# Two waits instead of one for the four expert products of an iteration

### What does this kernel compute?

```python
h = x @ Wm + bm
t = h.reshape(bs * L_ * H, HD)                      # H = 8 heads of HD = 32
w = softmax(t @ expert_emb)                         # E = 16 experts
topw, topi = top_k(w, 2)
hmid = gelu(einsum('td,edi->tei', t, W1) + b1)      # I = 128, all experts computed
eo = einsum('tei,eio->teo', hmid, W2) + b2
out = (take_along_axis(eo, topi[:, :, None], 1) * topw[:, :, None]).sum(1)
x = x + out.reshape(bs, L_, d) @ Wo + bo
```

### What does the change do?

`up_e(v)` had one wait ahead of its four products, for Gelu 2v - 2 (the count 2v - 1). Now the first two products wait for Gelu 2v - 3 and the last two for Gelu 2v - 2: each pair waits for the Gelu that last read the set that it writes. Products, banks and order stay.

```diff
                     def up_e(v):
 
                         e, k = v // KD, v % KD
-                        if v >= 1:
-                            pe.wait_ge(sem["hmid_ready"], at(turn, "hmid_ready", max(2 * v - 1, 1)))
                         for j in range(4):
+                            if j % 2 == 0 and 2 * v + j // 2 >= UP_SETS:
+                                pe.wait_ge(sem["hmid_ready"], at(turn, "hmid_ready", 2 * v + j // 2 - UP_SETS + 1))
                             rows = slice(32 * j, 32 * j + 32)
                             bank = 2 * ((2 * v + j // 2) % UP_SETS) + j % 2
                             ins = pe.matmul(ps[:, bank, :], w_e1[rows, e, :], tT[rows, k, :], start=True, stop=True)
```

### Where does the old version spend its time?

One profiled execution on the slowest core, in us unless ns is written; L12 is line 12 of the kernel. 1 busy time (PEld: TensorE's weight loads), 2 busy tenths in 40 slices (PEclk: granted clock), 3 DMA queues, 4 the chain that ended last, 5 costly groups with the idle time before them and its releaser, 6 DMA issues.

```text
span 2530.7 us, 37289 instructions
## 1 busy us (share of the span) xinstructions
PE 2244.0 (89%) x14030; PEld 1277.2 (50%) x14030; DVE 1770.5 (70%) x2350; ACT 1726.6 (68%) x3468; POOL 1038.1 (41%) x577
## 2 busy tenths in 40 slices
PE   4898999989889898998998989898898998989888
PEld 2564545562465454655255545455425654545542
DVE  4677979764467797976456779797645678879753
ACT  2556959567655795946855578694685548788667
POOL 0001838643200293853410049395250005748515
PEclk9999999989999899999999989899999998989999
DMA  7000101003100010100410001010040000010013
GB/s 219 10 1 18 42 26 42 18 9 105 51 10 1 18 51 18 50 10 10 123 32 9 1 26 42 25 43 9 17 131 9 1 1 34 34 34 34 9 47 101
DMA packets 46212, 93.03 MB, mean 37 GB/s; under 512 B 9809, under 2 KB 27857, under 8 KB 46033
## 3 DMA queue, kind: packets, MB, share of 16 engines
q1 hardware_dynamic: 46032, 90.65, 11.5%
HBM read 87.22 MB, written 3.41 MB: 36 GB/s over the span
## 4 chain that ended last, share of the span: by engine, by line
PE 62%; DVE 14%; ACT 12%; issue 9%; POOL 2%; DMA 0%; SPq 0%; ACTq 0%; DVEq 0%; POOLq 0%
PE ps L1701 18%; PE ps L1695 9%; PE ps L1733 5%; PE ps L1487 5%; PE ps L1504 4%; PE ps L1398 4%; ACT region L796 3%; PE ps L1519 3%; DVE region L976 2%; DVE region L992 2%; ACT region L628 2%; PE ps L1428 2%; PE ps L1743 2%; DVE region L985 1%; PE ps L1494 1%
## 5 line engine op out<-in xcount | busy, mean ns | idle before, releaser
L1695 PEld LDWEIGHTS ps<-ident,region 128*128 128x128 f32 x1920 | 248.7, 146 | 278.7 <-issue 222.3
L749 ACT ACTIVATE region<-region,small 128x510 f32<-128x510 f32 x512 | 368.0, 719 | 15.4 <-DVE xT L1213 9.2
L489 POOL TENSOR_TENSOR rstd<-var_eps,minus_half 128x2 f32<-128x2 f32 x56 | 44.5, 797 | 716.3 <-DVE var_eps L916 614.3
L757 ACT ACTIVATE region<-region 128x512 f32<-128x512 f32 x480 | 338.0, 707 | 0.3
L1213 DVE TENSOR_TENSOR_SCAN region<-region,ps 128x512 f32<-128x512 f32 x256 | 312.3, 1220 | 22.1 <-ACT region L749 3.9
L1695 PE MATMUL ps<-ident,region 128*128 128x128 f32 x1920 | 296.6, 281 | 31.9 <-ACT region L757 31.8
L534 POOL TENSOR_TENSOR region<-region 128x1024 f32<-128x1024 f32 x128 | 302.7, 2365 | 48.6 <-DVE region L1213 48.5
L628 ACT ACTIVATE region<-ps,region 128x256 f32<-128x256 f32 (+1 forms) x512 | 221.8, 445 | 147.4 <-DVE region L976 130.5
L1504 PE MATMUL ps<-ident,region 128*128 128x128 f32 x1408 | 206.2, 292 | 73.1 <-ACT region L612 23.7
L1701 PE MATMUL ps<-region,ident 128*128 128x512 f32 x512 | 265.1, 605 | 0.0
L548 POOL TENSOR_TENSOR region<-region 128x512 f32<-128x512 f32 x120 | 153.5, 1285 | 220.3 <-DVE region L1309 220.3
(11 more groups left out here) (257 smaller groups left out, 4266.3 us busy)
## 6 DMA issues: line engine op xcount, KB each, us to landing
region<-c_dram SPq DMA_DIRECT2D x64, 512.0 KB, 3.7
region<-gates_dram SPq DMA_DIRECT2D x256, 128.0 KB, 2.7
ctx_in<-in_ctx SPq DMA_DIRECT2D x8, 256.0 KB, 3.9
x_in<-in_x SPq DMA_DIRECT2D x8, 256.0 KB, 3.0
w_in<-in_inT SPq DMA_DIRECT2D x2, 1024.0 KB, 10.1
mask_in<-in_mask SPq DMA_DIRECT2D x8, 256.0 KB, 3.2
side<-in_side SPq DMA_DIRECT2D x8, 256.0 KB, 2.8
out<-x SPq DMA_DIRECT2D x8, 256.0 KB, 2.3
```

The costliest lines, as they stand in the source:

```text
L749: actv.activation(dA[:, p % 2, :].rearrange("p (g t) -> p g t", g=PAIR)[:, :, 1:], delta[:, m, :].rearrange("p (g t) -> p g t", g=PAIR)[:, ...
L757: actv.activation(buT[n % 2][:, tt, :], duT[:, tt, :], ACT.Copy, scale=bT[:, tt, n:n + 1])\
L1695: ins = pe.transpose(ps[:, BU_BANK + q % 4, of(0, tt)], buT[n % 2][:, tt, m * P:(m + 1) * P], ident[:])
```

### How fast was the old version?

| what | before |
|---|---|
| time, median of 3 | 2541.98 us |
| profiled execution: its own time / span | 2532.52 us / 2530.7 us |
| granted TensorE clock, mean | 0.962 of full speed |
| busy share: TensorE, VectorE, ScalarE, GpSimd | 89%, 70%, 68%, 41% |
| up products (L1733), matrix instructions | 1024, mean 642 ns |
| Gelu (L796) | 192 in its largest group, mean 1110 ns |
| chain of waits, share of L1733 / L796 | 5% / 3% of the span |

### What happened to the run time?

Run time went down by 0.61%.

The changed kernel takes 2525.88 us (median of 5 runs, 2522.88 to 2530.25) against 2541.98 us before: a ratio of 0.9939, 95% interval 0.9924 to 0.9953, so 12 to 19 us less.

The account below looks back on a forecast made before the run. TensorE and ScalarE waiting for each other were taken to bound the expert stage; 0.2 us saved in about 25 of 32 iterations, 5 us per turn, 20 us over four turns, gave 2522 us, range 2514 to 2560.

Parts of the forecast that it names:

- What bounded the stage: Expert stage: TensorE and ScalarE wait for each other in a loop, neither full, 2.34 us per iteration.
- the 0.34 us: Expert stage: TensorE, after a down block of about 0.93 us, is free 0.34 us before the up products start.
- What the change takes off: Up products: one wait of the first pair, which can then start as soon as TensorE leaves the down products.
- The size per iteration: Expert stage: new loop 4.25 us for two iterations plus some hand-over, about 2.15 us each, saving some 0.2 us.
- The number of iterations: Expert stage: gain in about 25 of 32 iterations, router and fillers holding the rest; 5 us per turn, 20 us in all.
- The way to the other side: Up products: second pair's first pass starts 0.43 us late; about 4 us per turn lost, 2557 us; slower had chance 0.40.
- The 0.43 us: Up products: delay of the second pair's first pass if it starts only with the first pair's second pass.

### Why was the prediction right, and where its terms were off?

- **What bounded the stage.** Said: TensorE and ScalarE waited for each other, four products and one Gelu after the other, 2.34 us per iteration, with TensorE free 0.34 us before it was let go. Shown, but for the size. A filler matmul that takes 0.32 us, put into each of 18 late iterations of the kernel before, made the iteration only 0.05 us longer and the stage 0.81 us. That puts the free time at 0.27 us; the 0.34 us rested on a down block (the four products of a `down_e`) of 0.93 us, and between two up blocks it takes 1.00 us.
- **What the change takes off.** Said: the first pair of an iteration's four up products starts as soon as TensorE is free. Shown, and it is the main cause: with the first pair released one Gelu earlier, two late iterations take 4.40 us in place of 4.69 us, and TensorE always has an instruction running there. With the change in iterations 14 to 31 alone the stage became 2.6 us shorter of the 3.0 us that the whole change gives, and the kernel took 8.6 us less (ratio 0.9966, 0.9953 to 0.9979).
- **The size per iteration.** Said: a loop of 4.25 us over two iterations and some hand-over, 2.15 us each, 0.2 us saved. Measured: 2.20 us, 0.14 us saved. The loop has the parts that were named, two up blocks, one Gelu and one down block; the down block was short by 0.07 us, the hand-overs make the rest. TensorE's own work is 2.07 us per iteration, and in every second one the second pair still waits 0.26 us for its Gelu.
- **The number of iterations: the term that was most mis-sized.** Said: 0.2 us in about 25 of 32 iterations, the rest held by the router and the fillers, 5 us per turn, 20 us in all. The usual stage of a turn became 2.97 us shorter: 0.53 us up to the first Gelu of iteration 6, 0.13 us in the iterations 6 to 13, and 2.31 us in the 18 from 14 on. The 0.53 us arose in the iterations 4 and 5, between fillers, where no gain was forecast. In the stretch with three down blocks per two iterations the loop is an up block (1.07), a Gelu, the up block behind it, and two down blocks (1.85), 5.26 us. That Gelu still releases the second pair, and the two down blocks wait behind that pair, so releasing the first pair early gains nothing: 5.25 us. With the change in iterations 1 to 13 alone, the stage became 0.36 us shorter: 0.53 us gained ahead of iteration 6, and 0.14 us lost again up to iteration 14.
- **The way to the other side.** Said: with a wait in the middle, the second pair's first passes might start only with the first pair's second ones, 0.43 us late, 2557 us; whether the order of the passes came from the instruction stream or from the array was left open. It didn't happen. The second pair's matrix instructions began at their Gelu's end, before the first pair's second passes, and the block took 1.40 = 1.14 + 0.26 us. Where the second pair came 2.2 us behind the first, in iteration 1, the first pair's second passes went first: no single order of the passes fits both iterations, so the order follows from what is ready. The 0.43 us was too low as well: in the kernel before, the second passes begin about 0.53 us behind the first. The Trainium skill, "TensorE: Matmul & The Clock Gate", section "The mechanism", says that matmuls start and end strictly in program order. Counted by products this trace agrees: the second pair starts behind the first (2477.50 to 2477.55 us against 2477.27) and ends behind it (2478.67 against about 2478.40). Counted by matrix instructions it doesn't, since the late pair's first passes start before the early pair's second ones, and the measurement decides.
- **The time.** 2522 us was said, 2525.88 us measured. The four stages in the traces give 12.0 us less, not 20; the measured interval reaches from 12 to 19 us. Outside the stage no instruction of the program differs, and what lies beyond the 12 us fits the granted clock: set against a straight line of time by mean granted clock through 29 runs of the kernel before (1.7 us per thousandth), the changed kernel is 12.1 us quicker, an estimate that can be off by 1 or 2 us. So the 2522 us lay nearer to the measured median than its terms deserved, which is luck. The range, 2514 to 2560 us, reached over both signs, and the gain was given 0.48 against 0.40 for a loss: the trace before couldn't tell whether the pairs would overlap, so that they did was close to a coin toss.

### What carries over to other kernels?

When one wait guards work that fills several buffers, ask for each part which reader emptied its buffer; a part that can go one step earlier is worth at most the time in which the engine stands empty before that wait: here 0.27 us per iteration stood empty and 0.14 us of it was gained. Count the gain only in stretches where the early part's result, and not the later part's, is what the next engine or the next block waits for: here 18 iterations gained 2.31 us and the eight before them 0.13. Four products on different row groups could be split by a wait at no cost but the wait itself (1.40 us for a block of 1.14 us, with a wait of 0.26 us).

### What did the hardware show that I had not expected?

A single bf16 filler of 512 columns, put between products on 32-row groups and products on 32-column groups, delayed the latter by 0.32 us. In a row of six such fillers, which takes 1.47 us where one takes 0.39, each further one costs 0.22 us.

The granted clock fell in one turn and not in another after the same pause. The first up block behind ScalarE's table load, in the kernel before, turns 1 and 2 (timeline):

```profile
578.86 1.69 PE L1733 MATMUL ps<-region,w_e 32*128 32x512 f32 x8 [2.13 <-ACT region L796]
...
1200.82 1.14 PE L1733 MATMUL ps<-region,w_e 32*128 32x512 f32 x8 [2.12 <-ACT region L796]
```

In turn 1 the clock was 0.50, its lower level of 1.2 GHz, from 580 to 582 us and between the levels for a microsecond on either side; in turn 2 it stayed at 1.00 (2.4 GHz). The stage was 0.7 us longer for it (80.26 against 79.54 us). With the change in iterations 14 to 31 alone, three of four stages began that slowly. Over all traces it is 6 of the 12 stages in which iteration 1 has the old single wait, and 1 of the 12 in which its first pair goes early and TensorE stands still there for 1.07 us and not for 2.12. That the change makes slow starts rarer is not shown by so few.

Between the expert stages, too, the same instructions took 541.7 us three times in the profile of before, and 544.34, 541.96 and 543.96 us in that of the changed kernel. The last of each had a granted clock of 0.96 and of 0.95. Such steps are nearly as large as a turn's gain, so a change of this size is better read from the length of its own stage than from two spans.
